# Reordering the front of VectorE and ScalarE in a gated attention and FFN block, with fillers on TensorE at other places

**Profile.** How to read it: one execution, slowest core, us unless ns; L and a number is a source line. 1 busy time by engine, 2 the same in 40 slices (tenths; PEclk the granted TensorE clock), 3 DMA queues, 4 the chain that set the end, 5 groups by cost and what they waited for, 6 DMA issues and landing times.

```text
span 111.6 us, 1817 instructions
## 1 busy us (share of the span) xinstructions
PE 85.6 (77%) x596; PEld 55.6 (50%) x596; DVE 89.7 (80%) x183; ACT 73.3 (66%) x119; POOL 70.5 (63%) x96
## 2 busy tenths in 40 slices
PE   0020759999999219977999999999537999999970
PEld 0010523344476016336876776567435777877740
DVE  0499999939598799999999999979999977771211
ACT  5003799996556977037998988789968347763420
POOL 7044800008998598609999999869999999700000
PEclk9999999999999965699999999999995579999999
DMA  2999999500000000000000000000000000005022
GB/s 68 353 333 312 399 363 404 213 0 3 6 0 0 0 0 0 0 0 0 9 0 3 0 0 6 0 0 0 3 0 0 6 0 0 0 0 194 0 94 94
DMA packets 4857, 7.99 MB, mean 72 GB/s; under 512 B 366, under 2 KB 2415, under 8 KB 4848
## 3 DMA queue, kind: packets, MB, share of 16 engines
q1 hardware_dynamic: 4848, 7.87, 20.1%
HBM read 6.82 MB, written 1.05 MB: 71 GB/s over the span
## 4 chain that ended last, share of the span: by engine, by line
PE 52%; DVE 24%; ACT 9%; issue 8%; DMA 4%; DVEq 0%; SPq 0%
PE ebank L798 8%; DVE sbank L403 8%; PE fbank L782 7%; PE abank L798 6%; PE tbank L756 5%; PE abank L782 5%; PE tbank L757 5%; DVE zz L429 4%; DMA xs<-in_x 4%; DVE stats L349 3%; PE fbank L729 3%; ACT cq L575 2%; PE abank L734 2%; PE fbank L734 2%; ACT cl L582 2%
## 5 line engine op out<-in xcount | busy, mean ns | idle before, releaser
L326 POOL TENSOR_TENSOR tt<-zz,big 128x512 f16<-128x512 f32 (+1 forms) x22 | 24.2, 1115 | 19.8 <-ACT big L611 19.8
L315 POOL TENSOR_SCALAR_AFFINE_SELECT diag<-amf 128x512 bf16<-128x512 f32 (+1 forms) x50 | 32.9, 683 | 3.5 <-DVE amf L412 3.5
L756 PE MATMUL tbank<-diag,tt 128*128 128x128 bf16 x166 | 23.8, 234 | 13.1 <-POOL tt L326 4.6
L756 PEld LDWEIGHTS tbank<-diag,tt 128*128 128x128 f16 x166 | 17.1, 105 | 19.3 <-issue 9.8
L611 ACT ACTIVATE big<-zz 128x1024 f16<-128x1024 f32 (+1 forms) x15 | 14.8, 989 | 14.1 <-DVE zz L429 14.1
L757 PE MATMUL tbank<-diag,big 128*128 128x128 bf16 x166 | 23.8, 234 | 0.0
L403 DVE TENSOR_REDUCE sbank<-w0s 128x8 f32<-128x1024 bf16 (+1 forms) x15 | 17.2, 1145 | 3.6 <-DMA w0s<-in_L_ffn_W 3.6
L757 PEld LDWEIGHTS tbank<-diag,big 128*128 128x128 f16 x166 | 17.5, 105 | 0.2
L326 POOL TENSOR_TENSOR tt<-cs,big 128x512 f16<-128x512 f32 (+1 forms) x12 | 12.7, 1075 | 2.3 <-ACT big L611 2.3
L611 ACT ACTIVATE big<-cs 128x1024 f16<-128x1024 f32 (+1 forms) x10 | 10.0, 998 | 2.1 <-DVE cs L429 1.7
L782 PE MATMUL fbank<-w0t,xt 128*128 128x512 f32 x32 | 9.3, 417 | 0.0
(11 more groups left out here) (98 smaller groups left out, 155.1 us busy)
## 6 DMA issues: line engine op xcount, KB each, us to landing
cs<-in_ctx SPq DMA_DIRECT2D x4, 512.0 KB, 7.4
w0s<-in_L_ffn_W SPq DMA_DIRECT2D x7, 256.0 KB, 8.2
w1s<-in_L_ffn_W SPq DMA_DIRECT2D x4, 448.0 KB, 9.2
xs<-in_x SPq DMA_DIRECT2D x2, 512.0 KB, 4.7
out<-xs SPq DMA_DIRECT2D x3, 256.0 KB, 2.0
out<-xs SPq DMA_DIRECT2D x2, 128.0 KB, 1.8
prow<-in_L_xattn_x_scale SPq DMA_DIRECT2D x2, 0.0 KB
prow<-in_L_xattn_x_zp SPq DMA_DIRECT2D x2, 0.0 KB
```

Source lines behind the costliest of these rows:

```text
L315: pool.affine_select(out=diag[:, u % DIAGS, 0:w, :], in_=src, compare_op=ALU.is_equal, fill=0.0, base=0, pattern=[[0, w], [-1, P]], channe ...
L326: pool.tensor_tensor(tt[:, g % BUFS, cols], ZZ[g % len(ZZ)][:, cols], big[:, g % BUFS, cols], ALU.subtract).then_inc(t_pool, 1)
L756: pe.matmul(dst, tt[:, q, cols], diag[:, u % DIAGS, c, :], start=True, stop=False)
```

**Starting point.**

- median of 3 runs: 113.21 us
- profiled execution, its own time: 113.29 us
- its span: 111.6 us
- TensorE busy: 85.6 us (77%)
- VectorE busy: 89.7 us (80%)
- ScalarE busy: 73.3 us (66%)
- GpSimd busy: 70.5 us (63%)

**Task.**

```python
def fake_quant(x, scale, zp):                       # QMIN 0, QMAX 255
    q = jnp.clip(jnp.round(x / s + z), QMIN, QMAX)
    return (q - z) * s
def _quant_dequant_fp8(x):                          # per row, per 128 columns
    scale = jnp.maximum(amax, 0.0001) / FP8_MAX     # 448
    return (xr / scale).astype(jnp.float8_e4m3fn).astype(jnp.float32) * scale

# ctx_4096: 2 x 512 x 512; W0: 1792 x 512, W1: 512 x 1792, bfloat16
x = x + jnp.tanh(g_xattn[0]) * jnp.matmul(fake_quant(_layernorm(x)), fake_quant(ctx_4096))
D = _quant_dequant_fp8(bf16(_layernorm(x))) @ _quant_dequant_fp8(W0).T + bias0
D = bf16(gelu(D))
E = _quant_dequant_fp8(D) @ _quant_dequant_fp8(W1).T + bias1
x = x + jnp.tanh(g_ffn[0]) * bf16(E)
```

**Change tried.** On VectorE, `divide(0)` stands ahead of the third `spread`, the parameters are copied and `par_ready` is given ahead of the last one, `amax(1)` goes from ahead of the first layer norm's root to behind `quant_x(1)`, and the steps of groups 1 to 4 and the `amax` of groups 7 and 8 are set among the attention part; `divide(4)` and the two `amax` now stand ahead of the groups of x. On ScalarE, `move(0)` goes behind `move_q1` and `sum_rows(0)`, `large(1)` to (4) and the moves of groups 1 and 2 stand ahead of the second norm. The sums of rows get a PSUM bank of their own for each batch, and TensorE does `correct(0)` and `correct(1)` directly behind `attend(1)`, and `turn(1)` ahead of the second batch. Fillers: 8 ahead of `turn(0)`, 6 behind `turn(2)` and `turn(3)` (before: 6 behind each of `turn(1)` to `turn(5)`), 5 behind each of `turn(15)` to `turn(18)`.

```diff
@@ -91,8 +91,9 @@
...
-    FILL = {g: 6 for g in range(1, XG[1])}
-    NORM_AT = XG[0] - 2
+    FILL_FIRST = 8
+    FILL = {g: 6 for g in range(2, XG[0] - 1)}
+    FILL_LATE = {g: 5 for g in range(max(jobs_at) + 1, D0 + 2)}
     BIAS_AT = XG[0] - 1
...
@@ -181,7 +182,8 @@
...
         par = ebank[:, 0:6]
-        asum = tbank[0:SUM_ROW + 1, 1, 0:S]
+        ASUM = [FBANKS[2][0:SUM_ROW + 1, 0:S], FBANKS[0][0:SUM_ROW + 1, 0:S]]
...
@@ -453,25 +455,23 @@
...
             invert(0)
+            divide(0)
             dve.wait_ge(x_in[1], 16)
             spread(2)
-            divide(0)
+            dve.wait_ge(par_bc, 1)
+            at_pc = mark(dve.tensor_copy(pc[:, :], par))
             last = spread(3)
-            amax(1)
+            dve.wait_ge(dve_step, at_pc)
+            dve.reciprocal(rs[:, 1:2], S2)
+            dve.tensor_scalar(ss12, S1, S2, None, ALU.mult).then_inc(par_ready, 1)
             dve.wait_ge(dve_step, last)
...
-            dve.wait_ge(par_bc, 1)
-            chain(dve.tensor_copy(pc[:, :], par))
             dve.tensor_scalar(nf[:, 0:1], Z1, -1.0, MID, ALU.mult, ALU.add)
...
                 root_step(slice(0, TT), n)
-            floor_amax(1)
-            dve.reciprocal(rs[:, 1:2], S2)
-            dve.tensor_scalar(ss12, S1, S2, None, ALU.mult).then_inc(par_ready, 1)
             for n in range(3, 6):
...
@@ -480,7 +480,6 @@
...
                 root_step(slice(0, TT), n)
-            invert(1)
             dve.tensor_scalar(corner[:, 1:2], row, nf[:, 0:1], None, ALU.mult)
...
@@ -498,22 +497,22 @@
...
             dve.wait_ge(const_ready, 5)
-            for b in range(B):
-                quant_x(b * TB)
-                quant_x(b * TB + 1)
-                if b == 0:
-                    divide(1)
+            quant_x(0)
+            quant_x(1)
+            amax(1)
+            quant_x(2)
+            floor_amax(1)
+            quant_x(3)
+            invert(1)
             amax(2)
+            divide(1)
             floor_amax(2)
...
             floor_amax(3)
-            amax(4)
-            invert(3)
             divide(2)
-            floor_amax(4)
...
@@ -521,9 +520,14 @@
...
                 dve.wait_ge(x1_ready, i + 1)
-                last = spread(i)
+                spread(i)
+            amax(4)
+            invert(3)
+            divide(3)
+            floor_amax(4)
+            amax(XG[1] + 1)
             invert(4)
-            divide(3)
+            divide(4)
             add_attention(2)
...
@@ -535,19 +539,20 @@
...
             minus_mean(slice(0, TT))
-            divide(XG[0] - 1)
-            for g in XG:
-                amax(g)
-                floor_amax(g)
-                invert(g)
-                divide(g)
-            amax(XG[1] + 1)
+            amax(XG[1] + 2)
+            amax(XG[0])
+            floor_amax(XG[0])
+            invert(XG[0])
+            divide(XG[0])
+            amax(XG[1])
+            floor_amax(XG[1])
+            invert(XG[1])
             floor_amax(XG[1] + 1)
+            divide(XG[1])
+            invert(XG[1] + 1)
             subtract(XG[0])
-            amax(XG[1] + 2)
-            invert(XG[1] + 1)
             floor_amax(XG[1] + 2)
...
@@ -594,7 +599,7 @@
...
                 act.wait_ge(asum_done, b + 1)
-                act.activation(arow[:, b * S:(b + 1) * S], asum, ACT.Identity,
+                act.activation(arow[:, b * S:(b + 1) * S], ASUM[b], ACT.Identity,
                                bias=corner[0:SUM_ROW + 1, 0:1]).then_inc(arow_ready, 1)
...
@@ -650,32 +655,38 @@
...
             lift_ctx(1)
-            move(0)
             move_q1(0)
             move_q1(1)
+            sum_rows(0)
+            move(0)
+            large(1)
             quant_ctx(2)
-            sum_rows(0)
             quant_ctx(3)
...
             move_q1(3)
-            large(1)
+            large(2)
             sum_rows(1)
-            for g in range(1, G + 1):
+            large(3)
+            move(1)
+            large(4)
+            move(2)
+            normalise(0)
+            normalise(1)
+            move(3)
+            normalise(2)
+            normalise(3)
+            large(5)
+            move(4)
+            large(6)
+            move(5)
+            for g in range(XG[1], G + 1):
                 if g >= MOVE_FIRST:
                     move(g - 1)
-                if g == NORM_AT:
-                    move(g - 1)
-                    normalise(0)
-                    normalise(1)
-                    large(g + 1)
-                    normalise(2)
-                    normalise(3)
-                    continue
                 if g + 1 < G:
                     large(g + 1)
-                if 2 <= g < MOVE_FIRST:
+                if XG[1] < g < MOVE_FIRST:
                     move(g - 1)
...
@@ -693,6 +704,10 @@
...
+            def fill(n, bank, src):
+                for _ in range(n):
+                    pe.matmul(bank, ident[:, :], src, start=True, stop=True)
...
@@ -716,9 +731,9 @@
...
                 if b:
-                    pe.wait_ge(arow_ready, b)
+                    pe.wait_ge(x1_ready, 1)
                 for c in range(KC):
-                    last = pe.matmul(asum, pick[:, SUM_ROW:], q1t[:, c, b * S:(b + 1) * S],
+                    last = pe.matmul(ASUM[b], pick[:, SUM_ROW:], q1t[:, c, b * S:(b + 1) * S],
                                      start=(c == 0), stop=(c == KC - 1))
...
@@ -758,14 +773,11 @@
...
-            def fill(n):
-                for _ in range(n):
-                    pe.matmul(ebank[:, :], ident[:, :], cl[:, 0, 0, :], start=True, stop=True)
...
                     pe.wait_ge(bias_in, 2 * 16)
+                    pe.wait_ge(arow_ready, B)
                 if n < 4:
...
@@ -799,18 +811,21 @@
...
+            pe.wait_ge(w0_in[0], 16)
+            fill(FILL_FIRST, FBANKS[3], w0s[:, 0, :])
             turn(0)
...
             add_ctx(0)
-            pe.wait_ge(op_ready, 2)
             add_q1(0)
...
             attend(1)
+            correct(0)
+            correct(1)
+            pe.wait_ge(arow_ready, 1)
             turn_q1(2)
             turn_q1(3)
-            correct(0)
-            correct(1)
+            turn(1)
             add_ctx(1)
...
@@ -818,11 +833,12 @@
...
             pe.wait_ge(brow_ready, B)
-            turn(1)
-            fill(FILL[1])
             for g in range(2, G):
                 turn(g)
-                fill(FILL.get(g, 0))
+                fill(FILL.get(g, 0), ebank[:, :], cl[:, 0, 0, :])
+                if g in FILL_LATE:
+                    pe.wait_ge(d_ready, len(JOBS) - 1)
+                    fill(FILL_LATE[g], FBANKS[2], cl[:, 0, 0, :])
                 if g == BIAS_AT:
...
```

**Effect.** The edit saved 4.6% of the run time.

The changed kernel took 108.87 us (median of 4 executions, 107.13 to 109.51) against 113.01 us for the kernel before in the same session (4 executions, 112.58 to 113.64). The ratio is 0.954, 95% interval 0.940 to 0.967.

The account below looks back on a forecast made before the run. It took VectorE's chain of waits to bound the kernel up to about 51 us, and TensorE's clock as second term: 113.2 - 2.8 (earlier first product) - 1.5 (late fillers) + 0.9 (half clock) = 109.8 us, range 107.0 to 112.6.

Parts of the forecast that it names:

- Two scans off the path: Between second norm and first FFN product: the scans of groups 7 and 8 leave VectorE's chain, 2.3 us less.
- The second norm ends 0.5 us earlier: Before the x groups: first norm about 1.1 us earlier, ScalarE's row gives most back, second norm only 0.5 us earlier.
- The first product starts 2.8 us earlier: At the FFN's start, about 51 us: first product some 2.8 us earlier, a shift that should last to the end.
- The first product starts at half clock: Fillers behind groups 4 and 5 gone, the first product may start at half clock: 1 to 2 us, counted as 0.9.
- Late fillers hold the clock: Clock fall from 84 to 91 us: 3.5 us saved, 1.2 us paid, 2.3 net; two chances in three, about 1.5.
- The first fillers change little: At the kernel's front: the eight first fillers end long before the first turn and change little; no time counted.

Follow-up runs that it names:

- the first profile: The profiled execution of the changed kernel in its first session, with nothing further edited; it took 109.22 us.
- the repeat: The changed kernel run once more without any edit, on a chip shared with the kernel before; 108.18 us against 112.28.

**Why the prediction was right in its total, and where its terms were off.**

The prediction was 109.8 us with a range of 107.0 to 112.6; 108.87 us was measured, 4.1 us under the kernel before. Its main term, two scans off VectorE's path, is shown. That the total came so near is in part luck: 1.5 us were credited to the late fillers, which gave nothing measurable, and the first fillers, counted as nothing, gave 0.5 to 1.1 us.

**Main cause.** The kernel became faster because VectorE's steps were reordered: before, it stood waiting for the attention's products (busy for 2.06 of 4 us from 22 to 26 us, and for 2.88 of 4 from 26 to 30) and then did two scans of W0 groups, 1.15 and 1.14 us, between the x groups and the FFN's first product. Three moves on VectorE alone, made in the kernel before, fill those waits (3.96 and 3.92 of 4 us) and take the scans off: the way from the second norm to `large` of group 15, ScalarE's scaling of one of the last W1 groups, fell from 38.4 to 35.9 us, and the kernel took 109.04 us against 112.28, where the whole change took 108.18 in that session. Putting back the two scans alone in the changed kernel cost 2.1 to 2.8 us (111.01 against 108.87 and 108.18), and brought the same way back from 35.8 and 36.6 us to 38.7. What the other parts add together is not shown, since the executions of one kernel scatter by 0.6 to 3.3 us, and the shortest execution with the three moves alone, 107.25 us, is below all four of the whole change in that session (107.80 to 108.57).

**Two scans off the path, 2.3 us.** Right in mechanism and size, by both experiments.

**The second norm ends 0.5 us earlier, because ScalarE's row of work gives most of the earlier start back.** In the first profile it ended 0.3 us later (35.24 against 34.90), and in that execution the granted clock had fallen to 0.50 at 21 us, so that the second batch's sum over ctx took 1.89 us where it took 1.04 in the repeat; there the clock stayed at 1.00 and the norm ended at 33.48 us, 1.4 us earlier. Against the run with three moves alone (33.94), where nothing ahead of the norm had been shortened, it is 0.5 us. The size was about right or too small, and smaller than what differs from one execution to the next. That ScalarE's row takes the gain back was not tested; the traces also show a wait that the prediction left out: ScalarE's rounding of ctx began 2.4 us earlier (9.67 against 12.09 us), but its second part then waited for the DMA of ctx until 11.11 us, and until 11.75 us in the repeat.

**The first product starts 2.8 us earlier, and this shift lasts.** This step failed in both halves, and the two errors nearly cancelled. The start came 3.8 us earlier, and 5.6 in the repeat. The prediction overlooked that ScalarE's new order takes the first half of x out of PSUM ahead of the scaling of group 7: before, that move stood behind the scaling, which waited for VectorE's division (the move began at 50.20 us). But the end goes by the product's second eight matmuls, which stand behind the turn of group 7: from their start the chain is TensorE's, and to `large` of group 15 it took 18.4 to 18.6 us in all eight profiles. They started 2.3 us earlier (52.58 against 54.83), and 3.2 in the repeat (51.64). The other 1.5 and 2.4 us were lost on the way: at half clock the first eight took 3.4 and 3.5 us instead of 1.9. With the clock full (fillers behind turns 4 and 5 put back) TensorE was busy for only 1.19 of 2 us behind them, because the turn of group 7 waited for the move of the second half of x, which still stood on ScalarE behind the scaling of group 8, and that waited for VectorE's division. With only the three moves on VectorE the first product started 14.5 us behind the norm, with the whole change 12.7 us, and yet the second eight started 17.5 and 18.2 us behind it.

**The first product starts at half clock, 0.9 us lost.** Right in kind, and about right in size. The changed kernel ran it at granted clock 0.50 (1.2 GHz). With the fillers behind turns 4 and 5 put back the clock was 1.00 (2.4 GHz), the way from the norm to `large` of group 15 was 0.3 to 1.2 us shorter than in the profiles at half clock with the same order, and the kernel took 107.20 us against 108.18 and 108.87. TensorE: Matmul & The Clock Gate in the Trainium skill, section "What's actually happening", says that the array starts throttled and that activity releases the throttle; these traces agree: 1.89 us for four matmuls of the first batch without earlier fillers, 1.04 with them.

**Late fillers hold the clock, 2.3 us at two chances in three.** The mechanism was right: with them the clock was 1.00 there in all five profiles, without them it fell to 0.50 in all three. The size was not. In the first pair of profiles the last part became 1.8 us shorter, but without late fillers the changed kernel took 108.75 us against 108.87 and 108.18, no measurable difference. The prediction took the 7 us at half clock of one trace for a fixed cost. Without the fillers the fall lasted about 3 us in the changed kernel, and nearly 7 us in the kernel with the three moves; why it differs is open. Nor do all executions without them lose the clock alike: the kernel before took 110.04 us at a mean clock of 0.984 in one and 113.38 us at 0.937 in another. And the last fillers, behind turn 18, take 1.03 us on the path.

**The first fillers change little, since they end long before the first turn.** Wrong. They ended at 12.06 us, when that turn had begun (11.86 us; without them it began at 10.18 us), because they start behind the parameters' matmul at 7.95 us, which waits for a DMA. Without them the matmuls of the first batch took up to twice as long, ScalarE waited 1.08 instead of 0.23 us for the sum of columns, the second norm came 0.7 us later, and the kernel took 109.32 us, 0.5 to 1.1 us more.

**What to carry to other kernels.**

Look for waits of the busiest engine early on, and for work of it without a near deadline that stands on the path later: moved into the wait it costs nothing, and no operation has to be faster. When an operation starts earlier, look for the next point that the chain passes whatever came before; here a first product that started 1.7 us sooner behind the norm brought no earlier end, because the next step behind it still waited for a move that stood behind a scaling on ScalarE. Judge fillers by several executions and by where they stand: before a stretch bound by TensorE they paid about 1 us by the medians, and in front of the second product they cost on the path almost what they gave.

**What the runs showed of the hardware.**

- In the same kernel the granted clock fell to 0.50 at 21 us in one profiled execution and stayed at 1.00 there in the repeat; four executions of the changed kernel had mean clocks of 0.898 to 0.951 and took 109.51 to 107.13 us, the highest clock the shortest time. The mean clock does not explain every scatter: the kernel before took 110.51 us and 113.38 us at the same mean clock of 0.937. TensorE: Matmul & The Clock Gate in the Trainium skill, section "What's actually happening", says that the window of activity runs free of the kernel's start, so that the moment of the switch varies; that agrees with this scatter, but no run here shows the window itself.
- After a fall the clock came back about 3 us later in one kernel (from 80 us on, TensorE busy for 1.96 and 2.00 of 2 us) and only after nearly 7 us in two others (0.50 from 84 to 90 us and from 79 to 85 us).
- The row PEclk reads 1.00 at the start of each trace, though the matmuls there have the durations of the half level: four of 128x512 took 1.89 us at 16 us of the span in the kernel before, and 1.04 us in the changed one. Early on the durations have to be read, not the row.
